# Channel norms with the deviations kept as two halves of 224 columns in each 32-row group

### What does this kernel compute?

```python
def _ln_c(v, eps=1e-6):
    m = jnp.mean(v, axis=-1, keepdims=True)
    s = jnp.var(v, axis=-1, keepdims=True)
    return (v - m) / jnp.sqrt(s + eps)

x = x + _L0_conv_ref(_ln_c(x), ...)   # 7x7 neighbourhood attention
t = t + _L0_ffn_ref(_ln_t(t), ...)    # spectral filters
x = x + _L1_conv_ref(_ln_c(x), ...)   # sums along lines and columns
t = t + _L1_ffn_ref(_ln_t(t), ...)    # batch norm, then a recurrence of 3136 steps
```

### Which lines change?

The matrix that sums the squares becomes two, each 32 columns wide: `half_w[:, 0, :]` holds 1/128 in its first 16 columns and zeros in the others, `half_w[:, 1, :]` the reverse. The sums of the first 224 columns of a chunk go to the first 16 rows of its group and those of the last 224 to the other 16, in the same 224 columns of the bank, by two accumulating matmuls. The root and the reciprocal so work on 128 x 224. The spread multiplies only the 32 rows of a group (a row tile) with a 32 x 128 matrix that picks one half, twice for each chunk; chunks 0 to 2 come first, then the fourth after its wait. `spread_w` is now made by VectorE from `ident` instead of by GpSimd, and has half the size. TensorE's filler matmuls read the same first 512 16-bit columns of it as before.

```diff
-        spread_w = sb("spread_w", [C, 4, C])
+        spread_w = sb("spread_w", [C, 2, C])
+        half_w = sb("half_w", [C, 2, 32])
...
-        S2 = SIDE[:, 4 * CH:6 * CH].rearrange("p (s n) -> p s n", s=2)
+        S2 = SIDE[:, 4 * CH:5 * CH].rearrange("p (s n) -> p s n", s=2)
+        picks = SIDE[:, 5 * CH:5 * CH + 10]
...
                 def variances(i):
-                    for u in range(4):
-                        pe.wait_ge(ln_sq, ln * NCH + 4 * i + u + 1)
-                        mm = pe.matmul(bank[4][32 * u:32 * u + 32, 0:CH], mean_w[:, 0:32], S1[:, u, :],
-                                       start=True, stop=True)
+                    for h in range(2):
+                        for u in range(4):
+                            if h == 0:
+                                pe.wait_ge(ln_sq, ln * NCH + 4 * i + u + 1)
+                            mm = pe.matmul(bank[4][32 * u:32 * u + 32, 0:HC], half_w[:, h, :], S1[:, u, h * HC:(h + 1) * HC],
+                                           start=(h == 0), stop=(h == 1), skip_group_check=True)
                     mm.then_inc(ln_var, 1)
 
                 def spread(i):
+
+                    def half(u, h):
+                        return pe.matmul(bank[5 + u % 3][:, h * HC:(h + 1) * HC], spread_w[32 * u:32 * u + 32, h, :],
+                                         S2[32 * u:32 * u + 32, 1, :], start=True, stop=True, skip_group_check=True)
+
                     pe.wait_ge(ln_rstd, ONE + ln * NCH // 4 + i + 1)
-                    for u in range(4):
-                        if u == 3:
-                            pe.wait_ge(ln_out, ONE + ln * NCH + 4 * i + 1)
-                        pe.matmul(bank[5 + u % 3][:, 0:CH], spread_w[:, u, :], S2[:, 1, :], start=True, stop=True).then_inc(ln_spread, 1)
+                    for h in range(2):
+                        for u in range(3):
+                            mm = half(u, h)
+                            if h:
+                                mm.then_inc(ln_spread, 1)
+                    pe.wait_ge(ln_out, ONE + ln * NCH + 4 * i + 1)
+                    half(3, 0)
+                    half(3, 1).then_inc(ln_spread, 1)
...
-                    act.activation(S2[:, 0, :], bank[4][:, 0:CH], ACT.Sqrt, bias=eps[:, j:j + 1]).then_inc(ln_std, 1)
+                    act.activation(S2[:, 0, :], bank[4][:, 0:HC], ACT.Sqrt, bias=eps[:, j:j + 1]).then_inc(ln_std, 1)
...
+            dve.wait_ge(consts, 1)
+            link(dve.tensor_reduce(picks[:, 0:8], ident[:, :].rearrange("p (g j) -> p g j", j=16), AX.X, ALU.add))
+            link(dve.tensor_reduce(picks[:, 8:10], picks[:, 0:8].rearrange("p (u h) -> p h u", u=4), AX.X, ALU.add))
+            dve.tensor_scalar(spread_w[:, :, :], picks[:, 8:10].unsqueeze(2).broadcast_to([C, 2, C]), 1.0 / 16, None,
+                              ALU.mult).then_inc(spread_set, 1)
```

More of the change, by code:

```diff
@@ L32 @@
 CPI = T // CH
+HC = CH // 2
 TP = 112
@@ L419, in _ @@
             pool.memset(window, OUTSIDE).then_inc(window_set, 1)
-            pool.memset(spread_w[:, :, :], 0.0).then_inc(pool_set, 1)
+            pool.memset(half_w[:, :, :], 0.0).then_inc(pool_set, 1)
             pool.wait_ge(pool_set, 2)
-            for u in range(4):
[L423 to L426, removed]
+            for h in range(2):
+                pool.memset(half_w[:, h, 16 * h:16 * h + 16], 1.0 / C).then_inc(pool_set, 1)
             for n in range(3):
@@ L607, in _ @@
             pe.wait_ge(gates, 1)
-            pe.wait_ge(spread_set, 4)
+            pe.wait_ge(spread_set, 1)
+            pe.wait_ge(pool_set, 4)
             norm(0)
```

### What did one profiled run look like?

The page is one execution under the profiler, slowest core; times in us unless marked ns, Lnnn a source line. Parts: engine busy times, 40 slices in busy tenths (PEclk is TensorE's granted clock), DMA queues, the critical chain, the costliest instruction groups (busy, mean ns, idle before and its releaser), DMA issues.

```text
span 3716.7 us, 165832 instructions
## 1 busy us (share of the span) xinstructions
PE 3284.6 (88%) x68813; PEld 1797.1 (48%) x68813; DVE 1516.6 (41%) x3464; ACT 1568.5 (42%) x5664; POOL 622.7 (17%) x754
## 2 busy tenths in 40 slices
PE   5999999987799999978777888888888888888888
PEld 3455555534588888868323333333333333333333
DVE  4766676685677777759884000000000000000000
ACT  3566575632466666632214333333333333333333
POOL 1011010125644444433010000000000000000000
PEclk8999999998799999989888999999999999999999
DMA  5000000035222222244000000000000000000000
GB/s 98 6 9 13 20 2 19 8 117 164 75 41 41 41 41 41 41 112 130 0 0 2 4 4 4 4 4 4 4 4 4 4 4 4 4 4 4 4 4 5
DMA packets 191635, 101.59 MB, mean 27 GB/s; under 512 B 127793, under 2 KB 179445, under 8 KB 189119
## 3 DMA queue, kind: packets, MB, share of 16 engines
q1 hardware_dynamic: 188584, 85.96, 9.8%
q0 software_dynamic: 2896, 13.64, 1.0%
HBM read 56.67 MB, written 42.14 MB: 27 GB/s over the span
## 4 chain that ended last, share of the span: by engine, by line
PE 29%; ACT 15%; issue 6%; DVE 3%; DVEq 0%; ACTq 0%; POOL 0%; POOLq 0%
PE bank L875 24%; ACT WORK L1081 14%; PE bank L580 1%; PE bank L859 1%; PE bank L867 1%; PE bank L595 1%; DVE N L1148 1%; PE bank L852 0%; DVE sums L1406 0%; PE bank L586 0%; DVE sums L1405 0%; DVE X L1422 0%; PE bank L822 0%; ACT A L1070 0%; DVE N L1159 0%
## 5 line engine op out<-in xcount | busy, mean ns | idle before, releaser
L884 PE MATMUL bank<-spread_w 128*32 128x512 f16 x11656 | 1157.4, 377 | 0.0
L875 PEld LDWEIGHTS bank<-WORK,WT 128*32 128x32 f32 x25088 | 494.7, 108 | 1120.7 <-ACT WORK L1081 1117.7
L1081 ACT ACTIVATE WORK<-bank 128x4 f32<-128x4 f32 x3136 | 542.9, 173 | 1156.3 <-PE bank L875 1156.3
L875 PE MATMUL bank<-WORK,WT 128*32 128x4 f32 x25088 | 770.0, 183 | 184.7 <-ACT WORK L1081 9.4
L1452 DVE COPY WORK<-bank 112x128 f32<-112x128 f32 x112 | 32.7, 292 | 1622.6 <-PE bank L867 1622.6
L1352 DVE COPY G<-bank 128x512 f32<-128x512 f32 x784 | 496.0, 685 | 162.5 <-PE bank L767 98.5
L1029 ACT COPY G<-bank 128x512 f32<-128x512 f32 x784 | 418.8, 594 | 229.6 <-PE bank L767 148.4
L789 PE MATMUL bank<-G,E 128*32 128x128 f32 x12544 | 406.7, 276 | 3.2 <-issue 3.2
L538 POOL TENSOR_TENSOR WORK<-X,WORK 128x112 f32<-128x112 f32 x112 | 53.3, 476 | 1758.5 <-ACT WORK L1081 1758.5
L884 PEld LDWEIGHTS bank<-spread_w 128*32 128x32 f16 x11656 | 347.6, 99 | 0.0
L789 PEld LDWEIGHTS bank<-G,E 128*32 128x32 f32 x12544 | 327.9, 110 | 24.3 <-issue 4.4
(11 more groups left out here) (209 smaller groups left out, 3533.1 us busy)
## 6 DMA issues: line engine op xcount, KB each, us to landing
u_freq_d<-u_f POOLq DMA_DIRECT2D x16, 784.0 KB, 4.6
u_in<-u_freq_d SPq DMA_DIRECT2D x49, 256.0 KB, 2.9
y_freq_d<-y_out SPq DMA_DIRECT2D x196, 64.0 KB, 1.6
y_in<-y_freq_d SPq DMA_DIRECT2D x16, 784.0 KB
out_dram<-WORK SPq DMA_DIRECT2D x448, 14.0 KB
A<-in_x_dram SPq DMA_DIRECT2D x4, 1568.0 KB, 21.4
x_parked_d<-X SPq DMA_DIRECT2D x4, 1568.0 KB, 5.9
X<-x_parked_d SPq DMA_DIRECT2D x4, 1568.0 KB, 10.3
```

Source lines behind the costliest of these rows:

```text
L875: mm = pe.matmul(bank[s][o:o + C // 4, B * t:B * t + B], WT[:, WV_R, o:o + C // 4], prev, start=False, stop=True, skip_group_check=True)
L884: pe.matmul(bank[6][o:o + C // 4, :], filler[:, o:o + C // 4], filler[:, 0:512], start=True, stop=True, skip_group_check=True)
L1081: act.activation(ys[:, s, B * t:B * t + B], bank[s][:, B * t:B * t + B], ACT.Sigmoid).then_inc(y_ready, 1)
```

### How fast was the old version?

| | |
|---|---|
| time, median of 3 runs | 3717.17 us (3715.25 to 3722.0) |
| the profiled execution: time, span | 3718.61 us, 3716.7 us |
| mean granted TensorE clock | 0.967 of full speed |
| busy over the span | PE 88%, VectorE 41%, ScalarE 42%, GpSimd 17% |
| the four norms together | 28 groups: 24 followed by another, 4 that end a norm |
| median of one subtraction (L1148), one multiply (L1159) | 0.612 us, 0.614 us |
| one square root (L928), one reciprocal (L1153) | 0.633 us, 2.953 us |

### What was expected?

TensorE was taken to set the pace in the norms: 24 periods at 1.6 us less give 38 us, four norm ends 12, together 50, of which 45 were kept. Forecast 3671 us, between 3653 and 3689.

### Did it help?

Run time went down by 0.58%.

The changed kernel takes 3697.1 us (median of 4, 3690.1 to 3698.67) against 3716.28 us before, measured again beside it: a ratio of 0.9942 (95% interval 0.9924 to 0.9959), 0.6% faster. The forecast gain was 46 us; 19 came.

The account below looks back on a forecast made before the run.

Parts of the forecast that it names:

- The steady group: One period of four chunks inside a norm, paced by TensorE: from 8.25 us to 6.7 us, 1.6 less.
- The first three row tiles: In a group's spread: twelve overlapping passes of 224 columns, estimated at 1.2 us from attention's passes.
- the fourth alone: Last part of a group's spread: four passes running alone after one multiply, 0.85 us with fill.
- the wait for the first multiply: In the spread, before the fourth tile: a 0.6 us multiply, partly hidden, entered in the period as 0.4 us.
- The end of a norm: Last group's root, reciprocal and spread, 5.92 us with nothing to overlap: 3 us off each norm, 12 us.
- The norms together: All four norms: 38 us from 24 steady periods and 12 us from the norms' ends, 50 us.
- together 50 us; I keep 45: Whole kernel: 50 us gained in the norms, 45 kept since the first norm may only move the wait to loads.
- The way to the other side: In the norms: less busy TensorE lowers the clock, period near 11 us, kernel about 3780 us; slower had chance 0.04.

### Why was the prediction right in the norms and wrong in the time?

**Main cause of the outcome: the norms gave 41 us, and attention took back 20, some 18 of them because the change moved its code.** Attention is a loop over four images, and at each turn packets with TensorE's code are fetched anew. The change puts 65 more instructions ahead of the loop. From where the loop begins now, TensorE stops after six of the 42 passes of the projections to q, k and v, and the next 16,384 bytes of code come only when the 1568 KB store of the previous image is all but through: 3.4 to 3.8 us of standing still for each of images 2 to 4, and the lower clock behind it. Those projections took 21.0, 20.9 and 20.4 us in place of 15.5. The old norm with 65 idle instructions ahead lost as much (attention 633.8 us for 615.8, kernel 3733.6 us for 3715.9). The new norm with the loop moved on to 256 instructions behind its old place had attention at 617.8 us and the kernel at 3687.8, and with its code left alone but the store held back until the projections were through, at 616.9 us and the kernel at 3678.9 us; the changed kernel had 635.4 us and 3697.1. Of the remaining 2 us, 1.8 come with the new norm itself: the projections of the first image start at a granted clock of 0.57, where they started at 1.00, and took 17.3 us in place of 15.5. The Trainium skill, "Runtime: NRT & Kernel Launch", section "Instruction fetch mechanics", says that code comes in blocks of 16 KiB and that a taken branch out of the window stops the engine until its block is fetched. The traces agree on the block (16,384-byte packets); the long stop stands not at the branch but six passes behind it. The page calls the cost of a block boundary mostly hidden, and here, behind the store, a late block cost 3.4 to 3.8 us.

**The steady group: right, a little short.** The prediction had a group of four chunks at 6.7 us; it takes 6.90, from 8.25. The first three row tiles were cheaper than estimated (1.03 us, estimated 1.2), the fourth alone dearer (1.02, estimated 0.85), and the wait for the first multiply was 0.82 us where 0.4 was assumed: the subtractions end when the twelve passes do (both at 89.34 us in a steady group of the first norm), so nothing of the multiply (0.61 us) was hidden. Two slips in the prediction's arithmetic are small: its four passes at 0.45 × 224/448 make 0.90 us and not 0.85, and 3717 − 45 is 3672 and not 3671.

**The end of a norm: right.** 3 us a norm were forecast. In the third norm, from the last variance sums to the last multiply, it went from 11.3 us (1824.28 to 1835.60) to 8.3 (1818.54 to 1826.81). The four ends together gave 11.8 us of the 12. In both kernels the last spread of the third norm runs at or near the lower clock (mean granted clock 0.55 before, 0.50 after), after TensorE has stood idle for the root and the reciprocal.

**The norms together: 41 us of 50.** The 24 periods gave 29.7 us in place of 38, and there the missing 9 lie: 24 × (1.6 − 1.35) = 6 are the steady period's shortfall, and the second groups of the first and the third norm took 8.55 us each in place of 6.90. The windows view of the second and the third group of the first norm in the changed kernel (window: us, then each engine's busy time and instructions; granted clock, DMA share, GB/s):

```profile
68.70:77.30 8.60, 7.78 (x41) 3.85 (x40) 6.40 (x10) 4.52 (x7) 0.00 (x0) 0.80 0.24 25
77.30:84.20 6.90, 6.08 (x41) 3.20 (x40) 5.93 (x10) 3.71 (x7) 0.00 (x0) 1.00 0.24 26
```

The same work takes 8.6 us at a mean granted clock of 0.80 and 6.9 at 1.00.

**The step that failed: "together 50 us; I keep 45".** The sum counted what the change does inside the norms and took all other stages as fixed, but for a guess that the first norm's gain might be lost in waiting for loads. Attention stood in it at nothing, without a reason, and cost 19.6 us. Of the 26 us by which the time missed the forecast (3697.1 for 3671), 18 are the code that the change moved; without the holes the kernel took 3687.8 us (with 6.3 us of delay at its start that the added instructions cause) and 3678.9 us, both inside the range. The norms' 9 missing us would have been covered by the 5 held back and the width of the range.

**The way to the other side: not seen in the norms.** The fear was that shorter row tiles would leave TensorE less busy and pull its clock down through the norms, for about 3780 us. Steady groups ran at a granted clock of 1.00. What the lower clock did cost is small: the two groups at 8.55 us, and 1.8 us at the start of attention.

**Smaller entries.** The stretch before the first norm was 3.7 us shorter and the filter stage 5.6 us longer than before. The stretch before the first norm also differed by 1.9 us between two kernels that are alike up to there (55.5 and 53.6 us). The filter stage took 963.9 to 970.6 us in the kernels with the new norm. There the trace offers a reason for part of it: the loads of the filter matrices start with the last subtraction of the second norm, which came only 1.7 us earlier (792.8 for 794.5 us), while the norm ended 4.9 us earlier. A later copy that waits for loads then starts no sooner than before, 126.8 us behind the norm's end in place of 121.6. The timeline before, and then of the changed kernel:

```profile
929.36 1.88 DVE L1317 COPY M_st<-m_rows 118x2048 f16<-118x2048 f16 x1 [22.24 <-DMA V_st<-ar_v]
```

```profile
929.67 1.88 DVE L1335 COPY M_st<-m_rows 118x2048 f16<-118x2048 f16 x1 [23.18 <-DMA V_st<-ar_v]
```

But with the new norm and the store of attention held back, the copy came 122.8 us behind the norm's end. The change also moved the code of the filters, by 129 instructions. No run separates these, and what makes the stage vary stays open.

### What carries over to other kernels?

A change that adds instructions to an engine's stream moves all the code behind it, and a loop far from the change can win or lose by it; after a change, compare every stage, not only the one that was changed. An engine idle on "issue" with no semaphore behind it, while a large transfer runs, can point to code that comes late; a code packet that lands just before the engine goes on supports it. "Issue" alone does not: TensorE also stands 12.2 us on it ahead of the first norm in all five kernels, where the program has waits for other engines. The remedy is to hold the transfer back until the loop has run past its first blocks (here that gave 18 us, with the code left where it lay). A gain of an inner stage is best summed by group and by norm's end, as here, and the term that stands on the wait between two engines (the first multiply, 0.82 us) deserves its full duration.

### What did the runs show of the hardware that was not expected?

- Fetches of TensorE's code are delayed by the kernel's own transfers: with the 1568 KB store under way, the second packet after the loop's turn started 6.5 to 6.6 us after the first, without it 3.1 to 3.5 us, and where TensorE stood waiting it went on 1.2 to 1.4 us after the packet's end.
- A hole of 3.4 to 3.8 us had a second price: behind it the granted clock was 0.61 of full speed on average (second image, 4.4 us), so that the projections of an image lost 4.9 to 5.5 us in all.
- 191 increments of a semaphore at the head of TensorE's stream are not free: its first matmul moved from 7.59 to 31.36 us, and with 65 of them, in the kernel before, from 7.05 to 11.98.
- Twelve float32 passes of 224 columns in three row tiles took 1.03 us, four in one row tile 1.02 us, in a stretch with a granted clock of 1.00.
